# A graph-attention kernel: f1 added by TensorE in bfloat16 parts, the first batches and the layer change reordered, and products of a zero tile at the start

### Which function is being tuned?

```python
h = jnp.maximum(_layernorm(x, axis=-1), 0.0)
x = x + _L0_gnn_ref(h, adj, L0_gnn_W, L0_gnn_a)
h = jnp.maximum(_layernorm(x, axis=-1), 0.0)
x = x + _L1_gnn_ref(h, adj, L1_gnn_a0, L1_gnn_a1, L1_gnn_a2, L1_gnn_a3, L1_gnn_bias)
...
# layer 0
h = jnp.matmul(input, W)
f1 = jnp.einsum('bnf,f->bn', h, a1)
f2 = jnp.einsum('bnf,f->bn', h, a2)
e = jax.nn.leaky_relu(f1[:, :, None] + f2[:, None, :], negative_slope=ALPHA)
logits = jnp.where(adj > 0, e, NEG_BIG)
attention = jax.nn.softmax(logits, axis=1)
return jax.nn.elu(jnp.matmul(attention, h))
...
# layer 1: alpha is leaky(einsum(h * a_k, h)) where adj == k + 1
alpha = jax.nn.sigmoid(alpha)
return jnp.einsum('bij,bjd->bid', alpha, h) + bias
```

### What does the change do?

f1 is no longer added by POOL and ACT. It is split into three bfloat16 parts (its upper 16 bits, and the upper bits of two remainders, `remainders` on POOL); one product against the identity turns the parts and f2's upper bits into 16 rows (`feature_rows`, copied out of PSUM by DVE). For each block TensorE then adds two products in PSUM: `pen` against the identity, which transposes it, and `pick`, a matrix of zeros and ones that selects and sums the three rows of f1. Before batch 0 TensorE multiplies a zero tile (`idle`, 98 products in all) into a bank that batch 0 leaves alone, ahead of and between its first instructions. `features(0)` and the loads of adj come earlier, and around the step where layer 0 ends (`due`) layer norm, the transposed parts and the penalties are issued in another order. Buffers are laid out accordingly.

```diff
-        f_cols = sb("f_cols", [P, 2, C, 2])
-        arg = sb("arg", [P, 2, C, N])
+        f_cols = sb("f_cols", [P, 2, 4, C])
+        f_rows = sb("f_rows", [4 * C, 2, P], BF16)
         hT = sb("hT", [P, 2, N])
...
+        def upper(q, k):
+            return f_cols[:, q, k, :].bitcast(BF16)[:, 1::2]
+
+        def uppers(q):
+            return f_cols[:, q, :, :].rearrange("p k c -> p (k c)").bitcast(BF16)[:, 1::2]
...
+        def due(s, ahead):
+
+            return range(s + ahead + (s > B), min(s + ahead + (s >= B), 2 * B - 1) + 1)
+
...
+            def make_pick():
+
+                for i, k in enumerate((0, 2, 3)):
+                    if i:
+                        pool.wait_ge(pick_sb, i)
+                    nc.gpsimd.affine_select(out=picks[:, :], in_=picks[:, :], compare_op=ALU.not_equal, fill=1.0,
+                                            base=-k * C, pattern=[[-1, C]], channel_multiplier=1).then_inc(pick_sb, 1)
+                pool.wait_ge(pick_sb, 3)
+                nc.gpsimd.tensor_copy(pick[:, :, :], picks[:, :].unsqueeze(2).to_broadcast([4 * C, C, P])).then_inc(
+                    pick_sb, 1)
 
...
-            def arguments(b):
-
-                q = b % 2
-                pool.wait_ge(pen0, b + 1)
+            def remainders(b):
                 pool.wait_ge(f_sb, b + 1)
-                if b >= 2:
-                    pool.wait_ge(s_ps, C * (b - 1))
-                for c in range(C - 1):
-                    last = nc.gpsimd.tensor_scalar(arg[:, q, c, :], pen[:, q, c, :], f_cols[:, q, c, 0:1], 1.0,
-                                                   ALU.add, ALU.mult)
-                last.then_inc(arg_sb, 1)
+                nc.gpsimd.tensor_tensor(f_cols[:, b % 2, 2, :], f_cols[:, b % 2, 0, :], upper(b % 2, 0),
+                                        ALU.subtract).then_inc(r1_sb, 1)
+                pool.wait_ge(r1_sb, b + 1)
+                nc.gpsimd.tensor_tensor(f_cols[:, b % 2, 3, :], f_cols[:, b % 2, 2, :], upper(b % 2, 2),
+                                        ALU.subtract).then_inc(r2_sb, 1)
...
-            load_adj(0)
-            for n in range(EARLY):
-                deviation(n)
-                load_adj(n + 1)
+            make_pick()
+            load_adj(1)
+            deviation(0)
+            deviation(1)
+            load_adj(2)
+            remainders(0)
+            deviation(2)
+            load_adj(3)
             for s in range(-1, 2 * B):
                 t, u = s, s - B
-                if has(t + 1):
-                    arguments(t + 1)
-                if EARLY <= s + 3 < 2 * B:
-                    normalise(s + 3)
+                if u >= 0 and has(u + 2):
+                    high_low(u + 2)
+                if u >= 0:
+                    for n in due(s, 4):
+                        if n == s + 5 and s == B:
+                            normalise(s + 3)
+                        deviation(n)
+                for n in due(s, 3):
+                    if n >= EARLY and not n == s + 3 == B + 3:
+                        normalise(n)
+                if has(t + 1) and t >= 0:
+                    remainders(t + 1)
                 if s + 5 < B:
                     load_adj(s + 5)
-                if has(u + 2):
+                if u < 0:
+                    deviation(s + 4)
+                if u in (-2, -1):
                     high_low(u + 2)
-                if s + 4 < 2 * B:
-                    deviation(s + 4)
...
+            def feature_rows(b):
+                dve.wait_ge(fT_ps, b + 1)
+                if b >= 2:
+                    dve.wait_ge(s_ps, C * (b - 1))
+                nc.vector.tensor_copy(f_rows[:, b % 2, :], f_rows_ps(b)).then_inc(fT_sb, 1)
...
+            nc.vector.memset(idle[:, :], 0.0).then_inc(idle_sb, 1)
             moments(0)
             merge(0)
             dve.wait_ge(WT_ps, 1)
             nc.vector.tensor_scalar(W_ext[:, D + 1:D + 2], psO[:, 1:2], 4.0, None, ALU.mult).then_inc(wide_sb, 1)
             moments(1)
             merge(1)
+            features(0)
+            normalise_early(1)
             penalty(0)
-            normalise_early(1)
             moments(2)
             merge(2)
+            feature_rows(0)
+            normalise_early(2)
             for s in range(-1, 2 * B):
                 t, u = s, s - B
-                n = s + 4
-                if s == -1:
-                    normalise_early(2)
                 if has(t):
                     leaky(t, 0)
                     leaky(t, 1)
-                if has(t + 1):
+                if has(t + 1) and t >= 0:
                     features(t + 1)
+                if t == 0:
+                    penalty(1)
                 if has(t - 2):
                     add_relu(t - 2)
+                if u in (-1, 0):
+                    relu_rows(u + 1)
                 if has(t - 2) and t >= B:
                     add_exp(t - 2)
+                if s < B:
+                    for n in due(s, 4):
+                        moments(n)
+                if s == B:
+                    moments(s + 4)
+                    merge(s + 4)
+                    moments(s + 5)
                 if has(u):
                     leaky_sum(u, 0)
                     leaky_sum(u, 1)
-                if n < 2 * B:
-                    moments(n)
-                    merge(n)
+                if u == -2:
+                    feature_rows(t + 1)
+                    transposed_parts(u + 2)
                 if has(t):
                     leaky(t, 2)
+                if has(t + 1) and 0 <= t < B - 2:
+                    feature_rows(t + 1)
+                if has(t):
+                    leaky(t, 3)
+                if t == B - 1:
+                    transposed_parts(1)
+                    scale_h(t)
+                if s <= B:
+                    merge(due(s, 4)[-1])
                 if has(t - 2) and t < B:
                     add_exp(t - 2)
-                if has(t):
-                    leaky(t, 3)
+                if u >= 0 and has(u + 2):
+                    transposed_parts(u + 2)
+                if 0 <= s < 2 * B - 2:
+                    penalty(s + 2)
                 if has(u - 2):
                     result(u - 2)
-                if s + 2 < 2 * B:
-                    penalty(s + 2)
-                if has(u + 2):
+                if s > B:
+                    for n in due(s, 4):
+                        moments(n)
+                if u >= 0 and has(u + 2):
                     relu_rows(u + 2)
-                    transposed_parts(u + 2)
-                if has(t):
+                if s > B:
+                    for n in due(s, 4):
+                        merge(n)
+                if has(t) and t < B - 1:
                     scale_h(t)
...
-            def last_sum(b):
-                act.wait_ge(pen0, b + 1)
-                act.wait_ge(f_sb, b + 1)
-                if b >= 2:
-                    act.wait_ge(s_ps, C * (b - 1))
-                nc.scalar.activation(arg[:, b % 2, C - 1, :], pen[:, b % 2, C - 1, :], ACT.Identity,
-                                     bias=f_cols[:, b % 2, C - 1, 0:1]).then_inc(arg3_sb, 1)
...
-                if has(t - 2) and t <= B:
+                if has(t - 2):
                     outputs(t - 2)
                 if has(t):
                     exponentials(t, 0)
+                    arguments(t, 2)
                 if has(t + 2):
                     features(t + 2)
+                if u in (-2, -1, 1):
+                    high(u + 2)
                 if has(t):
-                    arguments(t, 2)
                     arguments(t, 3)
-                if has(t + 1):
-                    last_sum(t + 1)
-                if has(t):
-                    exponentials(t, 1)
+                    for c in range(1, C):
+                        exponentials(t, c)
+                if t == 0:
+                    act.wait_ge(bias_sb, 1)
                 if has(u):
                     products(u, 0)
                     products(u, 1)
-                if t == 0:
-                    act.wait_ge(bias_sb, 1)
-                if u == 0:
-                    outputs(B - 1)
-                if has(u + 2):
-                    high(u + 2)
-                if has(t):
-                    exponentials(t, 2)
-                    exponentials(t, 3)
                 if has(u - 1):
                     watch(u - 1, 1)
                 if has(u) and u < B - 1:
                     watch(u, 0)
+                if u >= 0 and u != 1 and has(u + 2):
+                    high(u + 2)
                 if has(u):
...
+            def turn_over(count):
+
+                for _ in range(count):
+                    nc.tensor.matmul(ps[:, 5, 0:P], idle[:, :], idle[:, :], start=True, stop=True, skip_group_check=True)
+
+            pe.wait_ge(idle_sb, 1)
+            turn_over(56)
             pe.wait_ge(weights_in, 16 * WEIGHTS)
             pe.wait_ge(consts, CONSTS)
```

(123 more changed lines are left out.)

2 lines of the change are left out of this document (1 added, 1 removed).

### Where does the old version spend its time?

One profiled execution on the slowest core, in us unless ns is written; L12 is line 12 of the kernel. 1 busy time (PEld: TensorE's weight loads), 2 busy tenths in 40 slices (PEclk: granted clock), 3 DMA queues, 4 the chain that ended last, 5 costly groups with the idle time before them and its releaser, 6 DMA issues.

```text
span 279.7 us, 6026 instructions
## 1 busy us (share of the span) xinstructions
PE 248.3 (89%) x1989; PEld 221.4 (79%) x1989; DVE 214.2 (77%) x609; ACT 218.6 (78%) x387; POOL 208.9 (75%) x336
## 2 busy tenths in 40 slices
PE   0627799999999999998889899999999999999991
PEld 0526799999999999998667788888888888888880
DVE  2746569999999999999957887887978878766431
ACT  2127689999999999999817998888888888888880
POOL 4487659999999998887771799788797987874110
PEclk9999599999999999999999999999999999999998
DMA  5999952555454544000000001111111001111121
GB/s 139 233 230 236 230 80 24 80 66 76 71 78 73 74 78 70 2 5 0 0 2 0 2 0 40 40 39 40 37 40 37 24 17 40 39 40 37 39 77 40
DMA packets 26529, 17.32 MB, mean 62 GB/s; under 512 B 1665, under 2 KB 26497, under 8 KB 26497
## 3 DMA queue, kind: packets, MB, share of 16 engines
q0 software_dynamic: 8448, 8.39, 20.1%
q1 hardware_dynamic: 17616, 8.46, 10.9%
q10 hardware_dynamic: 432, 0.07, 0.2%
HBM read 21.11 MB, written 4.19 MB: 90 GB/s over the span
## 4 chain that ended last, share of the span: by engine, by line
PE 53%; ACT 22%; DVE 11%; issue 7%; POOL 2%; DMA 1%; ACTq 0%; DVEq 0%; POOLq 0%
PE ps L711 21%; PE ps L696 16%; ACT prob L521 9%; ACT logit L505 7%; PE ps L679 5%; PE ps L671 4%; DVE hn L342 4%; PE ps L633 3%; PE ps L660 3%; ACT arg L513 2%; PE ps L649 2%; ACT hT L528 2%; DVE stats L299 1%; DMA rows<-in_x_dram 1%; POOL rstd L204 1%
## 5 line engine op out<-in xcount | busy, mean ns | idle before, releaser
L216 POOL TENSOR_SCALAR xn<-rows,less_mean,rstd 128x128 f32<-128x128 f32 x116 | 67.2, 591 | 0.2
L711 PE MATMUL ps<-h,prob 128*128 128x128 f32 x512 | 60.0, 275 | 1.6 <-ACT prob L558 1.0
L383 DVE TENSOR_TENSOR logit<-ps,logit 128x1024 f32<-128x1024 f32 x32 | 39.1, 1224 | 28.6 <-ACT logit L551 28.6
L671 PE MATMUL ps<-hn,prob 128*128 128x128 f32 x512 | 60.8, 277 | 0.0
L696 PE MATMUL ps<-h_parts,ah_parts 128*128 128x512 f32 x192 | 60.1, 421 | 0.2 <-DVE hn L342 0.2
L711 PEld LDWEIGHTS ps<-h,prob 128*128 128x128 f32 x512 | 58.4, 192 | 1.9 <-issue 1.9
L671 PEld LDWEIGHTS ps<-hn,prob 128*128 128x128 f32 x512 | 59.1, 194 | 0.4 <-issue 0.4
L551 ACT ACTIVATE logit<-ps 128x1024 f32<-128x1024 f32 x32 | 32.7, 1024 | 23.1 <-PE ps L679 23.1
L505 ACT ACTIVATE logit<-ps,f_cols 128x512 f32<-128x512 f32 x64 | 41.0, 692 | 10.6 <-PE ps L660 10.5
L347 DVE CUSTOM_DVE_ANT_0 logit<-ps,logit 128x512 f32<-128x512 f32 x64 | 42.4, 679 | 7.7 <-ACT logit L505 7.6
L521 ACT ACTIVATE prob<-logit,neg_top 128x512 f32<-128x512 f32 x64 | 45.1, 736 | 1.6 <-DVE neg_top L347 1.6
(11 more groups left out here) (55 smaller groups left out, 340.8 us busy)
## 6 DMA issues: line engine op xcount, KB each, us to landing
codes<-in_adj_dram POOLq DMA_DIRECT2D x16, 512.0 KB, 5.9
rows<-in_x_dram SPq DMA_DIRECT2D x16, 256.0 KB, 7.0
out_dram<-res SPq DMA_DIRECT2D x16, 256.0 KB, 2.2
W_ext<-in_L_gnn_W_dram ACTq DMA_DIRECT2D x1, 64.0 KB, 2.6
gate<-in_L_gnn_a_dram SPq DMA_DIRECT2D x4, 0.5 KB, 6.1
bias_rows<-in_L_gnn_bias_dram SPq DMA_DIRECT2D x1, 64.0 KB, 6.3
a_cols<-in_L_gnn_a_dram ACTq DMA_DIRECT2D x2, 0.5 KB, 3.8
```

The lines of the kernel that those rows point to most:

```text
L216: last = nc.gpsimd.tensor_scalar(xn[:, q, c, :], rows[:, n % B, c, :], less_mean[:, q, c:c + 1], rstd[:, q, c:c + 1], ALU.add, ALU.mult)
L383: nc.vector.tensor_tensor(logit[:, two, :], ps[:, two, :], logit[:, two, :], ALU.add).then_inc(leaky1, 1)
L671: last = nc.tensor.matmul(psO[:, ci * D:(ci + 1) * D], prob[:, b % 2, c, ci * P:(ci + 1) * P], hn[:, c, :], start=(c == ci == 0), stop=(c ...
L711: last = nc.tensor.matmul(out1(b)[:, ci * D:(ci + 1) * D], prob[:, b % 2, c, ci * P:(ci + 1) * P], h2[:, b % 4, c, :], start=(c == ci == 0 ...
```

### What were the times without the change?

| what | value |
|---|---|
| median of 3 runs | 280.18 us (279.85 to 282.5) |
| the profiled execution: its time, its span | 281.49 us, 279.7 us |
| mean granted clock of TensorE | 0.984 |
| PE busy | 248.3 us (89%) |
| ACT busy | 218.6 us (78%) |
| DVE busy | 214.2 us (77%) |
| POOL busy | 208.9 us (75%) |
| L660, PE transposes of `arg` (x256) | 36.0 us |
| L228, POOL sums `arg` (x48) | 32.8 us |

### What was predicted before the run?

Three limits were taken: a chain of waits at the start, PE's work in steady layer 0, and PE's idle time at the layer change. Gains of 4.5 + 2 + 1 + 2 = 9.5 us gave 270.7 us, range 266.5 to 276.

### What happened to the run time?

New time over old: 1.194, so slower.

The changed kernel takes 337.3 us (333.06 to 341.53, 4 runs) where the kernel before takes 281.34 us (279.85 to 282.5, 4 runs). The ratio is 1.194, with a 95% interval of 1.180 to 1.209; it leaves out the slowest run, 341.53 us, which was in a slower state of the chip. The changed kernel is slower by 19%; the prediction had said faster by 3%.

The account below looks back on a forecast made before the run.

Parts of the forecast that it names:

- the price of a small product: Steady layer 0, on PE: 16 transposes (1.80 us) become 33 small products (1.98 us), at 0.06 us each.
- The other half of the argument: Steady layer 0: PE's work grows from 6.89 to about 7.07 us a batch, and that is the new period.
- The 1 us to be gained in the steady layer: Layer 0's steady batches: a period 0.09 us shorter than now, about 1 us over the layer.
- The start: First batches: first `hn` some 4.5 us earlier, by sums gone from POOL, earlier `features(0)`, and PE's first products at full clock.
- the 2.66 us that the next two batches take beyond two steady periods: The two batches after the first `hn`: 2 us of this 2.66 us excess was to go.
- The layer change: Where layer 0 ends, PE is busy 9.82 of 12 us; the new order should fill about 2 us.
- The slower case that was named: Steady batches wait for new hops, adding 0.7 us to 16 periods; about 284 us; slower by over 1% given 0.03.

### Why was the prediction wrong?

**The main cause: stationary tiles of 128 and of 16 rows that take turns on TensorE.** The change adds each row's number by 16 products a batch with a 16-row stationary tile, each between two products with a 128-row one. Every change of height makes a small product end 0.16 us after the one before instead of 0.06 us. There are about 30 of them a batch. With all tiles of these products made 128 rows tall, by zero rows (and a memset at the start) and with nothing else changed, the steps were 0.06 us, the steady period fell from 10.38 to 7.39 us, and the kernel took 282.88 us instead of 337.3 us. By the ratios to the kernel before, 1.194 and 1.010, that is nearly all of the loss. With the 16-row tile kept and the products sorted, four tall and then four low, it took 291.14 us, because heights then meet 8 times a batch. With 64 rows instead of 16 it took 335.0 us, in one run. The cause is therefore neither the number of products, nor the small tile as such, nor PSUM, nor the longer chain of hops.

The Trainium skill, TensorEngine Tiling (Array Packing), section Tiling Modes, says that a change of tiling mode drains TensorE, and lists 128, 64 and 32 rows as modes. The traces agree with what that would do: 0.16 against 0.06 us at each change between 128 and 16 or 64 rows, and 0.06 us between products of one height. They don't show the drain itself.

**The step that failed** was the price of a small product: "16 transposes (1.80 us) become 33 small products (1.98 us)", at 0.06 us each. That price was read from four products of the penalty in a row, all 128 x 128. It was carried over to products whose neighbours have another tile. The measured price in the mix is 0.16 us, so 33 products take about 5 us, and the period grew from 7.16 to 10.39 us where 7.07 us was forecast. The other half of the argument held: PE was said to set the new period by its own work, and it does; it was busy for 10.39 us of a period of 10.39 us. (The rows of the kernel before give ACT 6.72 and POOL 6.77 us, where the prediction has 6.73 and 6.76; nothing hangs on it.)

**The 1 us to be gained in the steady layer** wasn't there even with tiles of full height. The period is then 7.39 us, 0.24 us longer than the 7.15 us before, since the product that turns f1 into rows has a tile of 16 columns and pays the change of width twice: its own step is 0.15 us, and the 32 products behind it take 3.77 instead of 3.63 us. With that tile widened to 128 columns the period was 7.15 us and the kernel took 280.52 us. That equals the kernel before within the interval (ratio 0.995 to 1.005); PE was busy for 7.15 us of a stretch of 7.20 us, so PE does set this period too, 0.08 us above the forecast 7.07 us.

**The start** was to bring the first `hn` 4.5 us earlier, and 2 us more over the next two batches. The first `hn` came 2.1 us earlier in the changed kernel (26.71 against 28.83 us), and 2.9 to 4.0 us earlier in the three profiles with full-height tiles and the zero-tile products. The sums on POOL are gone from the path, as forecast. Two things took their place. In the changed kernel the small products of the first batches run at the lower clock, where a change of height makes a step of 0.22 us against 0.11 us with full tiles. With full tiles the first `hn` waits, by the chain of waits, for the new hops of the next batch: the remainders stand behind 1.76 us of layer norm in POOL's queue, and the rows made of them are copied by DVE ahead of that `hn`. The first products did run at the higher clock, as forecast: with the zero-tile products the first four transposes took 0.66 us, without them 1.12 us. It brought next to nothing, because the path then waits elsewhere: 0.38 us at the first `hn`, and 282.88 us for the kernel with them against 283.56 us without, which the intervals don't tell apart. Of the 2.66 us that the next two batches take beyond two steady periods, 2 us were to go; with full tiles and the zero-tile products 1.5 to 2.5 us of them are still there.

**The layer change** was to give 2 us and cost 7.5 us in the changed kernel. About 5 us of that goes away with full-height tiles. The remaining 2.3 us is the new order: PE waits 3.24 us for POOL's normalised rows and resumes at half the clock (the granted clock reads 0.50 from 156 to 158 us). With the old order from the last two batches on, this stretch took 25.80 us, just as before the change, and the kernel 280.18 instead of 282.88 us. By the time marks the old order is worth 1.7 us net; why the medians differ by 1 us more stays open.

**The slower case that was named**, new hops that hold up each batch by 0.7 us, had the right sign and the wrong mechanism. The hops are all present in the kernels with full tiles, which take 280 to 284 us and whose steady period PE sets; only the first `hn` waits for them.

### What carries over to other kernels?

Price a matrix product by its neighbours as well: on this chip a row of products of one tile shape ran at 0.06 us each, and a change of the stationary tile's height (128 to 64 or 16 rows) between bfloat16 products cost 0.10 us more, each way, and one of width (128 to 16 columns) 0.09 us on the way in and 0.14 us on the way back. Where small and large operands must mix on TensorE, pad the small one with zeros to the full tile, or group the products by shape. Before you add products that only keep the clock up, look whether the path to the first result runs through TensorE: here they nearly halved its first real products (1.16 instead of 2.10 us for the eight of `features`) and moved the first `hn` by 0.38 us. A new hop in an engine's queue should not stand ahead of work that is due sooner; this last is read from the chain of waits, and no run here tested it.

### What did the runs show of the hardware that was not expected?

- A product with a 64-row stationary tile among 128-row ones is as dear as one with 16 rows (periods of 10.41 and 10.38 us), and a padded one with 128 rows is the cheapest of all (7.39 us).
- Weight loads between equal tiles hide behind the running product: in the kernel with full-height tiles the loads of `pen` take 100 ns in the mean, yet each product, with new weights, ends 0.06 us after the last. The Trainium skill, TensorE: Matmul & The Clock Gate, section Part 3: Packing small matmuls, says in one place that loads overlap with running products only where the row group differs. Here products on all 128 rows overlapped with their neighbours' loads best, so for this stream the measurement decides against that sentence.
- Each product beside another shape of tile shows nearly the same duration (231 to 235 ns against 224 ns). The loss shows in the distance between products, which the chain of waits prints, and in PE's busy time.
- At the layer change a wait of 3.24 us was followed by TensorE at its lower clock (1.12 us for four transposes that take 0.63 us).
- In the first microseconds the granted clock says little: it reads 1.00 up to 14 us with and without the zero-tile products, while the first four transposes take 0.66 us in one case and 1.12 us in the other. In the kernel before it reads 1.00 up to 28 us, although 8 products of `features` take 2.10 us at 10 us.
- In the changed kernel the clock fell with TensorE busy all the time: PE is busy for all of 90 to 104 us, and the granted clock reads 1.00 up to 98 us, 0.60 and 0.55 in the next two stretches of 2 us, and 1.00 again from 102 us.
